# Down products of a gated-MoE block: which operand stays in TensorE, and where the sums stand

## The chip, the cores and the metric

The kernel runs on one core of a Trainium2 chip. A core has TensorE (PE in the rows: matmul; PEld: its weight loads), VectorE (DVE), ScalarE (ACT), GpSimd (POOL) and SyncE (SP), which work side by side and are ordered only by semaphores. The metric is the device time of one execution in microseconds; the median of several runs counts. One execution was also taken with a profile; its rows carry times from the start of the profiled span.

## The reference

For 2 sequences of 1024 tokens of width 128, the input is normalised to `xn`. Two attention layers (one global and causal, one with a window of 32 tokens) give `s`. Beside them a mixture-of-experts layer with 8 experts and a hidden size of 256 gives `y`. The output is `x + s * silu(y)`. The part that the change touches is the end of the expert layer:

```python
act = (up + 1.0) * gate * jax.nn.sigmoid(SWIGLU_ALPHA * gate)
out = jnp.einsum('nei,edi->ned', act, down_proj) + down_proj_bias
y = jnp.einsum('ned,ne->nd', out, combine.astype(out.dtype))
...
g = _silu(_L0_ffn_ref(...))
x = x + s * g
```

## The kernel before

All engines walk one list of steps that `schedule()` writes out by hand; each engine's program picks the steps that concern it, in that order. Up to about 178 us the list holds the projections, the routing and the global attention. Then comes the expert layer with the local attention laid between its steps; the change lies there.

**The expert loop.** The 2048 tokens are handled in 4 groups g of 512 (`CH`). A group has 16 steps r: 8 experts times 2 halves of the hidden size. Over all, step n = 16 g + r runs from 0 to 63, and each step has two halves in the list, ("F", n, 0) and ("F", n, 1). In half 0 TensorE forms the gate product of step n (three fp16 matmuls of 512 columns, L809) in one of three rotating PSUM banks (`RING`); in half 1 the up product (three more, L809) and then the down product of step n - 3 (`DOWN_LAG`). ScalarE reads the gate product with Silu (L938). VectorE evacuates the up product (L1293), multiplies the Silu's result by the routing weight (L1302) and both together (L1305). Their result is `up[:, m % 4, :]`, 128 hidden units on partitions by 512 tokens, fp32, and lies in the buffer `P`, by whose name the rows call it.

**The down product** (L837) keeps the weights `dnT[:, r, :]` (128x128, fp32) in TensorE and moves the 512 tokens of `up` through it. It adds into bank `Y`, with the 128 output features on partitions and the tokens along the bank. The group's first product (L835) adds the down bias times the routing weights, with only 8 rows in use. In the trace each fp32 product is two records of LDWEIGHTS and two of MATMUL.

**The way back of a group** is the step Y, in two parts. Part 0: ScalarE copies the bank to `yT` in SBUF (L945). Part 1, two halves of the list later: TensorE transposes `yT` in four pieces into bank `LO` (L849), so that tokens are on partitions, and ScalarE applies Silu on the way to `YS` (L954; the rows call it `pair_gt` or `pair_eq`). Bank `LO` is shared with the last projections and the local attention's values, so the transposes wait for whoever reads it (`value_bank_evacuated`, L547 to L553). TensorE may start the next group's sum as soon as L945 has read the bank. The last group is done in two halves of 256 columns. VectorE then multiplies by `x` and adds the input (L1315, L1316), and SyncE stores (L522).

**The local attention** is laid in eight blocks between the expert steps, at halves 14, 28, 42, 56, 72, 86, 100 and 114. In each, TensorE forms scores (L750, L752), ScalarE takes four exponentials (L921), and the values (L769), two transposes (L786, L791) and the projection (L796) follow. Exp and Silu are in different function tables of ScalarE, so each block has one ACT_TABLE_LOAD ahead of its exponentials and one ahead of the next Silu. Copy needs none. The way back of group 0 falls at halves 37 and 39, of group 1 at 69 and 71, of group 2 at 101 and 103 (right behind the exponentials of the block at 100), and group 3's at the end.

Of the kernel before, what the change touches and what calls it, by code (L numbers as in the profile page):

```python
# [18 lines left out]
B, S, D = 2, 1024, 128  # L19
# [60 lines left out]
def schedule():  # L80
# [127 lines left out]
    for g in range(B * NCH - 1):  # L208
        end = 2 * ((g + 1) * E * IT + DOWN_LAG)
        beside[end - 1].append(("Y", g, 0))  # L210
        beside[end + 1].append(("Y", g, 1))
    for g, at in ((0, SECOND_LOCAL + 6), (1, SECOND_LOCAL + 9), (2, SECOND_LOCAL + 2 * PAIR_HALVES + 9)):
        beside[at].append(("O", g))
    for n in range(B * HU + DOWN_LAG):
        for half in range(2):
            steps += [("F", n, half)] + beside[2 * n + half]
    steps += [("Y", B * NCH - 1, 0), ("Y", B * NCH - 1, 1), ("O", B * NCH - 1)]
    return steps, chain


def gated_attention_moe_kernel(nc, hidden, n1, n2, g_wq, g_kvd, g_ku, g_vu, g_wo, l_wq, l_wk, l_wv, l_wo,
# [8 lines left out]
    with ctx:  # L230
        def sb(name, shape, dt=fp32):
            return ctx.enter_context(nc.sbuf_tensor(name, shape, dt))

        def sem(name):
            return ctx.enter_context(nc.semaphore(name))
# [67 lines left out]
        up = P[:, 2, :].rearrange("p (a b) -> p a b", b=CH)  # L303
        yT = sb("yT", [128, CH])
        hides = yT[:, 0:64].bitcast(fp16)
        query = yT[:, 64:96].bitcast(fp16)
        YS = [pair_gt[:, :], pair_eq[:, :]]
# [28 lines left out]
        def chain_bank(step):  # L336

            return SIDE if step < NU + 2 else TURN

        def result_bank(g, i):  # L340

            return (LO, TURN)[i] if g == B * NCH - 1 else LO

        def result_parts(g):

            n = 2 if g == B * NCH - 1 else 1
            return [(i, slice(i * CH // n, (i + 1) * CH // n)) for i in range(n)]
# [70 lines left out]
        s_dn = sem("down_done")  # L418
        s_ys = sem("y_evacuated")
        s_yt = sem("y_transposed")  # L420
        s_yd = sem("y_gated")
# [111 lines left out]
        def _(pe):  # L533
            values_out = [0]
            tokens_out = [0]
            heads_out = [0]
            results_out = [0]
            side_read = [(s_pe_, 6)]
# [6 lines left out]
            def value_bank_evacuated():  # L545

                pe.wait_ge(s_o, B * T + values_out[0])  # L547
                if tokens_out[0]:
                    pe.wait_ge(s_xts, tokens_out[0])
                if heads_out[0]:  # L550
                    pe.wait_ge(s_pev, heads_out[0])
                if results_out[0]:
                    pe.wait_ge(s_yd, results_out[0])  # L553

# [244 lines left out]
            def ffn(n, part):  # L799
# [25 lines left out]
                if n >= DOWN_LAG and part == 1:  # L825
                    m = n - DOWN_LAG
                    g, r = divmod(m, E * IT)
                    if r == 0 and g > 0:
                        pe.wait_ge(s_ys, g)
                    if m == 0:  # L830
                        pe.wait_ge(s_wts, 4)
                        pe.wait_ge(*side_read[0])
                    if r == 0:
                        c = g % NCH
                        nc.tensor.matmul(Y, dnb[:, :], wT[:, g // NCH, c * CH:(c + 1) * CH], start=True, stop=False)  # L835
                    pe.wait_ge(s_a, m + 1)
                    nc.tensor.matmul(Y, dnT[:, r, :], up[:, m % 4, :], start=False, stop=r == E * IT - 1).then_inc(s_dn, 1)  # L837

            def y_back(g, k):
                if k == 1:  # L840
                    for i, at in result_parts(g):
                        pe.wait_ge(s_ys, g + i + 1)
                        if i == 0:
                            value_bank_evacuated()
                            results_out[0] = g + 1
                        else:
                            pe.wait_ge(s_x1, B * T + NPAIRS)
                        for x0 in range(at.start, at.stop, 128):
                            last = nc.tensor.transpose(result_bank(g, i)[:, x0:x0 + 128], yT[:, x0:x0 + 128], ident)  # L849
                        last.then_inc(s_yt, 1)  # L850

            steps = {"P": first_weights, "Q": qkv, "R": router, "G": global_step, "PV": values_step, "S": local_scores, "L": local_step, "F": ffn, "Y": y_back,
                     "W": weights, "V": low_weights, "K": keep_busy}
# [6 lines left out]
        def _(act):  # L860
# [79 lines left out]

            def y_back(g, k):
                if k == 0:
                    act.wait_ge(s_dn, (g + 1) * E * IT)
                    for i, at in result_parts(g):
                        nc.scalar.activation(yT[:, at], Y[:, at], ACT.Copy).then_inc(s_ys, 1)  # L945
                else:
                    c = g % NCH
                    if g == 0:
                        act.wait_ge(s_cw, B)
                    if c == 0 and g > 0:  # L950
                        act.wait_ge(s_st, g * 16)
                    for i, at in result_parts(g):
                        act.wait_ge(s_yt, g + i + 1)
                        nc.scalar.activation(YS[c][:, at], result_bank(g, i)[:, at], ACT.Silu).then_inc(s_yd, 1)  # L954

# [415 lines left out]
```

## Time and profile before

| | us |
|---|---|
| median of 3 runs | 386.77 (385.36 to 387.63) |
| profiled execution, its own time | 385.07 |
| its span, first to last instruction | 383.3 |

So 1.8 us of the profiled execution lie around its span, and the median of the runs is 1.7 us above the profiled one. In a timeline row the first number is the start and the second the length of what is merged in the row. For a TensorE row the end of a matmul overlaps the start of the next, so the time that a matmul occupies the array is read from the start of one row to the start of the next.

### The profile page before, as it was taken

The page shows a single profiled execution, that of the slowest core. Times are in us where ns is not written, and L with a number is a line of the kernel's source. Part 1 is how long each engine was busy: PE and PEld are TensorE (multiplying, and loading weights), DVE is VectorE, ACT ScalarE, POOL GpSimd, SP SyncE. Part 2 cuts the span into 40 slices and gives each one's busy share as a digit, 9 for nine tenths or more (in the row PEclk, how much of TensorE's full clock was granted, in tenths as well). Part 3 has the DMA queues.
Part 4 walks back from the last instruction along what each step waited for, and adds up shares of the span by engine and source line. Part 5 has one row for each costly group of instructions (what it writes and reads, how often), then busy time and mean ns, then how long its engine had stood idle before and what let it go on. Part 6 is the DMA issues. An engine that isn't in the chain of part 4 may idle for free.

```text
span 383.3 us, 6160 instructions
## 1 busy us (share of the span) xinstructions
PE 347.8 (91%) x2181; PEld 157.7 (41%) x2181; DVE 299.3 (78%) x731; ACT 243.1 (63%) x306; POOL 10.3 (3%) x26
## 2 busy tenths in 40 slices
PE   1888889999999998999999799997999999999995
PEld 1652233233223223333554445644455454545451
DVE  5886977776674775787999997799985896858774
ACT  1689899999998999993363362633636355452631
POOL 6300000000000000000000000000000000000000
PEclk9999999999999999999999999999999999999998
DMA  5940360030002037104203242030132420301000
GB/s 148 311 108 2 50 240 3 0 70 2 0 20 51 2 127 169 12 15 70 15 6 109 34 83 78 3 94 17 26 60 41 153 94 3 109 0 29 1 2 27
DMA packets 54430, 22.84 MB, mean 60 GB/s; under 512 B 40128, under 2 KB 50032, under 8 KB 54144
## 3 DMA queue, kind: packets, MB, share of 16 engines
q1 hardware_dynamic: 54400, 22.44, 23.4%
q8 instruction: 18, 0.29, 0.3%
q14 instruction: 12, 0.10, 0.1%
HBM read 13.16 MB, written 1.11 MB: 37 GB/s over the span
## 4 chain that ended last, share of the span: by engine, by line
PE 68%; DVE 14%; ACT 12%; issue 5%; DMA 1%; DVEq 0%; ACTq 0%
PE ps L809 18%; PE ps L690 13%; PE ps L837 11%; ACT P L910 6%; PE ps L677 5%; PE ps L769 3%; PE ps L630 3%; PE ps L660 2%; ACT L938 2%; PE ps L702 2%; ACT P L938 2%; PE ps L719 1%; PE ps L752 1%; PE ps L750 1%; ACT P L921 1%
## 5 line engine op out<-in xcount | busy, mean ns | idle before, releaser
L910 ACT ACTIVATE P<-ps 128x1024 f32<-128x1024 f32 x144 | 134.9, 1047 | 9.0 <-PE ps L677 8.4
L938 ACT ACTIVATE P<-ps,gub 128x512 f32<-128x512 f32 x64 | 43.2, 686 | 65.4 <-PE ps L809 62.8
L690 PE MATMUL ps<-P,v 128*32 128x512 f32 x576 | 76.7, 605 | 1.1 <-DVE oT L1263 0.9
L837 PE MATMUL ps<-P,dnT 128*128 128x512 f32 x128 | 65.7, 596 | 0.1
L1293 DVE TENSOR_SCALAR P<-ps,gub 128x512 f32<-128x512 f32 x64 | 47.8, 746 | 16.5 <-PE ps L809 16.5
L809 PE MATMUL ps<-xh,guh 128*128 128x512 f16 x128 | 48.7, 380 | 4.5 <-ACT P L938 4.4
L1302 DVE SCALAR_TENSOR_TENSOR P<-P,wb 128x512 f32<-128x512 f32 x64 | 43.8, 684 | 6.3 <-ACT P L938 6.1
L809 PE MATMUL ps<-xl,guh 128*128 128x512 f16 x128 | 48.5, 379 | 0.0
L809 PE MATMUL ps<-xh,gul 128*128 128x512 f16 x128 | 48.5, 379 | 0.0
L1305 DVE SCALAR_TENSOR_TENSOR P<-P 128x512 f32<-128x512 f32 x64 | 44.3, 692 | 2.2
L677 PE MATMUL ps<-qkT 32*128 32x512 f16 x288 | 28.5, 383 | 4.3 <-ACT P L910 3.9
L837 PEld LDWEIGHTS ps<-P,dnT 128*128 128x128 f32 x128 | 23.8, 190 | 12.7 <-issue 2.8
L677 PEld LDWEIGHTS ps<-qkT 32*128 32x128 f16 x288 | 8.0, 90 | 50.3 <-ACT P L910 47.4
L809 PEld LDWEIGHTS ps<-xh,guh 128*128 128x128 f16 x128 | 12.5, 98 | 22.2 <-issue 10.1
L928 ACT ACTIVATE oT<-ps 128x512 f32<-128x512 f32 x8 | 4.8, 597 | 24.3 <-PE ps L774 24.3
L921 ACT ACTIVATE P<-ps 128x512 f32<-128x512 f32 x32 | 17.4, 595 | 3.5 <-PE ps L752 3.4
L809 PEld LDWEIGHTS ps<-xl,guh 128*128 128x128 f16 x128 | 12.5, 98 | 15.2 <-issue 10.9
L809 PEld LDWEIGHTS ps<-xh,gul 128*128 128x128 f16 x128 | 12.5, 98 | 15.1
L690 PEld LDWEIGHTS ps<-P,v 128*32 128x32 f32 x576 | 11.3, 108 | 13.8 <-issue 4.4
L1263 DVE COPY oT<-ps 128x512 f32<-128x512 f32 x16 | 11.0, 690 | 6.3 <-PE ps L690 6.3
L938 ACT ACT_TABLE_LOAD x9 | 11.5, 1283 | 5.3 <-PE ps L690 5.1
L750 PE MATMUL ps<-outside,far 128*128 128x256 f16 x64 | 14.8, 273 | 0.0
(155 smaller groups left out, 426.1 us busy)
## 6 DMA issues: line engine op xcount, KB each, us to landing
wb<-combine_rows SPq DMA_DIRECT2D x8, 1024.0 KB, 5.7
P<-_L_ffn_gate_up_proj_dram SPq DMA_DIRECT2D x4, 512.0 KB, 6.6
vb<-kz SPq DMA_DIRECT2D x2, 1024.0 KB, 5.6
xs<-in_L_attn_hidden_dram SPq DMA_DIRECT2D x4, 256.0 KB, 3.9
P<-in_L_ffn_down_proj_dram SPq DMA_DIRECT2D x1, 1024.0 KB
qkT<-stk SPq DMA_TRANSPOSE x32, 2.5
kz<-qkT SPq DMA_DIRECT2D x16, 32.0 KB, 2.0
vb<-v SPq DMA_DIRECT2D x32, 9.0 KB, 1.9
```

What stands on the lines that cost most here:

```text
L630: last = nc.tensor.matmul((PR0, PR1)[i][:, j * n:(j + 1) * n], xT[:, (2 * i + j) * 128:(2 * i + j + 1) * 128], wproj[ph][:, :], start=True ...
L677: last = nc.tensor.matmul(banks[c], kT[32 * c:32 * c + 32, b, kt * 128:(kt + 1) * 128], qT[32 * c:32 * c + 32, b, :, t * 128:(t + 1) * 128 ...
L690: last = nc.tensor.matmul(OB[32 * c:32 * c + 32, :], v[:, b, kt, c, :], P[:, u % 4, c * 512:(c + 1) * 512], start=first, stop=u in ENDS)
L750: nc.tensor.matmul(s[:, i * J * QW:(i + 1) * J * QW], far[:, :], band, start=True, stop=False)
L809: last = nc.tensor.matmul(RING[m % 3], w[:, 4 * e + quarter, :], src[:, b, x0:x0 + CH], start=(w, src) == (guh, xh), stop=w is gul)
L837: nc.tensor.matmul(Y, dnT[:, r, :], up[:, m % 4, :], start=False, stop=r == E * IT - 1).then_inc(s_dn, 1)
L910: nc.scalar.activation(P[:, u % 4, part * 1024:(part + 1) * 1024], PAIR[(2 * u + part) % 3], ACT.Exp, scale=EXP_SCALE).then_inc(s_ex, 1)
L921: nc.scalar.activation(local_p(lt)[:, 2 * half:2 * half + 2, :, :].rearrange("p a j q -> p (a j q)"), LS[n % 2], ACT.Exp, scale=EXP_SCALE) ...
L938: nc.scalar.activation(act_in[:, n % 4, :], RING[(2 * n) % 3], ACT.Silu, scale=ALPHA / ACC, bias=gub[:, e, i:i + 1]).then_inc(s_gs, 1)
L1293: nc.vector.tensor_scalar(up[:, n % 4, :], RING[(2 * n + 1) % 3], gub[:, e, IT + i:IT + i + 1], ACC * (1.0 + LIMIT), ALU.add, ALU.min).the ...
L1302: nc.vector.scalar_tensor_tensor(a, a, SILU_MAX, wb[:, r // IT, :], ALU.min, ALU.mult).then_inc(s_gw_, 1)
L1305: nc.vector.scalar_tensor_tensor(up[:, m % 4, :], up[:, m % 4, :], ACC * (1.0 - LIMIT), a, ALU.max, ALU.mult).then_inc(s_a, 1)
```

## The change

The down product swaps its operands. For each 128 of the 512 tokens, that part of `up` (128x128) is loaded into TensorE and the weights `dnT[:, r, :]` (128x128) move through it; so one product with 512 moving columns becomes four with 128. The bias product is cut in the same way. The sum in bank `Y` then has tokens on partitions, as the output needs it, and ScalarE reads it there with Silu. The copy to `yT`, the transposes and the second part of step Y are gone; the one part that is left stands where the copy stood. TensorE starts the next group's sum when that Silu has read the bank (`s_yd` in place of `s_ys`), and bank `LO` is not used for it any more. Two small masks that lay in `yT` get a buffer of their own.

```diff
@@ schedule @@
-        beside[end - 1].append(("Y", g, 0))
-        beside[end + 1].append(("Y", g, 1))
+        beside[end - 1].append(("Y", g))
...
-    steps += [("Y", B * NCH - 1, 0), ("Y", B * NCH - 1, 1), ("O", B * NCH - 1)]
+    steps += [("Y", B * NCH - 1), ("O", B * NCH - 1)]
@@ TensorE @@
-                if results_out[0]:
-                    pe.wait_ge(s_yd, results_out[0])
...
                     if r == 0 and g > 0:
-                        pe.wait_ge(s_ys, g)
+                        pe.wait_ge(s_yd, g)
...
-                        nc.tensor.matmul(Y, dnb[:, :], wT[:, g // NCH, c * CH:(c + 1) * CH], start=True, stop=False)
+                        for i in range(CH // 128):
+                            nc.tensor.matmul(Y[:, i * 128:(i + 1) * 128], wT[:, g // NCH, c * CH + i * 128:c * CH + (i + 1) * 128], dnb[:, :],
+                                             start=i == 0, stop=False, skip_group_check=True)
                     pe.wait_ge(s_a, m + 1)
-                    nc.tensor.matmul(Y, dnT[:, r, :], up[:, m % 4, :], start=False, stop=r == E * IT - 1).then_inc(s_dn, 1)
-
-            def y_back(g, k):
-                if k == 1:
-                    for i, at in result_parts(g):
-                        pe.wait_ge(s_ys, g + i + 1)
-                        if i == 0:
-                            value_bank_evacuated()
-                            results_out[0] = g + 1
-                        else:
-                            pe.wait_ge(s_x1, B * T + NPAIRS)
-                        for x0 in range(at.start, at.stop, 128):
-                            last = nc.tensor.transpose(result_bank(g, i)[:, x0:x0 + 128], yT[:, x0:x0 + 128], ident)
-                        last.then_inc(s_yt, 1)
+                    for i in range(CH // 128):
+                        last = nc.tensor.matmul(Y[:, i * 128:(i + 1) * 128], up[:, m % 4, i * 128:(i + 1) * 128], dnT[:, r, :], start=False,
+                                                stop=r == E * IT - 1, skip_group_check=True)
+                    last.then_inc(s_dn, 1)
@@ ScalarE @@
-            def y_back(g, k):
-                if k == 0:
-                    act.wait_ge(s_dn, (g + 1) * E * IT)
-                    for i, at in result_parts(g):
-                        nc.scalar.activation(yT[:, at], Y[:, at], ACT.Copy).then_inc(s_ys, 1)
-                else:
-                    c = g % NCH
-                    if g == 0:
-                        act.wait_ge(s_cw, B)
-                    if c == 0 and g > 0:
-                        act.wait_ge(s_st, g * 16)
-                    for i, at in result_parts(g):
-                        act.wait_ge(s_yt, g + i + 1)
-                        nc.scalar.activation(YS[c][:, at], result_bank(g, i)[:, at], ACT.Silu).then_inc(s_yd, 1)
+            def y_back(g):
+
+                c = g % NCH
+                act.wait_ge(s_dn, (g + 1) * E * IT)
+                if g == 0:
+                    act.wait_ge(s_cw, B)
+                if c == 0 and g > 0:
+                    act.wait_ge(s_st, g * 16)
+                for i, at in result_parts(g):
+                    nc.scalar.activation(YS[c][:, at], Y[:, at], ACT.Silu).then_inc(s_yd, 1)
```

On TensorE, at the way back of group 0 (halves 39 and 40; L835 is the bias product of group 1, L837 a down product, L630 a projection, L791 a transpose of the local attention, L849 the transposes of `yT`), this stands before:

```order
L835 MATMUL ps<-wT,dnb 128x512 [waits y_evacuated]
L837 MATMUL ps<-P,dnT 128x512 [waits act_done]
L630 MATMUL ps<-wproj_l,xT 128x192 [waits xT_written,projection_evacuated,o_evacuated]
L630 MATMUL ps<-wproj_l,xT 128x192
L791 MATMUL ps<-k,on 128x128 [waits o_normalised]
L791 MATMUL ps<-k,on 128x128
L849 MATMUL ps<-k,yT 128x128 [waits xT_written,projection_evacuated,o_evacuated,y_evacuated]
L849 MATMUL ps<-k,yT 128x128 x3
L809 MATMUL ps<-xh,guh 128x512 [waits up_evacuated]
```

and this in the changed kernel, whose lines have other numbers (L826 bias, L830 down, L799 gate and up):

```order
L826 MATMUL ps<-dnb,wT 128x128 [waits y_gated]
L826 MATMUL ps<-dnb,wT 128x128 x3
L830 MATMUL ps<-dnT,P 128x128 [waits act_done]
L830 MATMUL ps<-dnT,P 128x128 x3
L620 MATMUL ps<-wproj_l,xT 128x192 [waits xT_written,projection_evacuated,o_evacuated]
L620 MATMUL ps<-wproj_l,xT 128x192
L781 MATMUL ps<-k,on 128x128 [waits o_normalised]
L781 MATMUL ps<-k,on 128x128
L799 MATMUL ps<-xh,guh 128x512 [waits up_evacuated]
```

Behind the transposes of the local attention the next gate product now follows at once; the transposes of `yT` and their wait for the readers of bank `LO` are gone.

On ScalarE, behind the exponentials of the local block at half 100 (`local_scores_done`), where the way back of group 2 stands, before:

```order
L921 ACTIVATE P<-ps 128x512 [waits local_scores_done,local_pv_done]
L921 ACTIVATE P<-ps 128x512 [waits local_scores_done]
L945 ACTIVATE yT<-ps 128x512 [waits down_done]
L938 ACT_TABLE_LOAD [waits act_done]
L938 ACTIVATE P<-ps,gub 128x512 [waits gate_done]
L954 ACTIVATE pair_gt<-ps 128x512 [waits y_transposed,result_stored]
```

and in the changed kernel (L903 the exponentials, L932 the Silu of bank `Y`, L920 the Silu of the gate products):

```order
L903 ACTIVATE P<-ps 128x512 [waits local_scores_done,local_pv_done]
L903 ACTIVATE P<-ps 128x512 [waits local_scores_done]
L932 ACT_TABLE_LOAD [waits result_stored]
L932 ACTIVATE pair_gt<-ps 128x512 [waits down_done]
L920 ACTIVATE P<-ps,gub 128x512 [waits act_done,gate_done] x2
```

The table load of the Silu has moved ahead of the instruction that reads bank `Y`. The number of table loads is the same. VectorE's and SyncE's orders are unchanged.

## Rows read from the trace of the kernel before

**Rows 1.** The page: busy time and share of the span by engine.

```profile
PE 347.8 (91%) x2181; PEld 157.7 (41%) x2181; DVE 299.3 (78%) x731; ACT 243.1 (63%) x306; POOL 10.3 (3%) x26
```

**Rows 2.** Stretches: PE, PEld, DVE, ACT, POOL busy, clock, DMA share, GB/s.

```profile
188.30:223.30 35.00, 32.35 (x157) 17.04 (x156) 33.72 (x65) 16.23 (x23) 0.00 (x0) 1.00 0.22 50
...
255.30:265.20 9.90, 7.95 (x33) 3.65 (x31) 9.45 (x23) 2.09 (x4) 0.00 (x0) 1.00 0.35 105
265.20:376.80 111.60, 108.25 (x537) 56.97 (x537) 89.50 (x152) 53.24 (x75) 0.00 (x0) 1.00 0.17 45
```

**Rows 3.** Timeline of TensorE: one down product, as it stands in most steps.

```profile
255.09 1.02 PE L837 MATMUL ps<-P,dnT 128*128 128x512 f32 x2
255.94 0.38 PE L809 MATMUL ps<-xh,guh 128*128 128x512 f16 x1
```

**Rows 4.** Timeline of TensorE: two fp32 products of 128 moving columns.

```profile
286.01 0.61 PE L796 MATMUL ps<-wo_l,onT 128*128 128x128 f32 x4
286.45 0.38 PE L809 MATMUL ps<-xh,guh 128*128 128x512 f16 x1
```

**Rows 5.** All weight loads of line 796: shortest, median, longest in ns.

```profile
L796 PEld LDWEIGHTS ps<-wo_l,onT x32: 186/191/192, 217.4 to 374.6; 128*128 128x128 f32 x32
```

**Rows 6.** Timeline of TensorE: the transposes of group 1.

```profile
289.85 0.60 PE L849 MATMUL ps<-k,yT 128*128 128x128 f32 x4
290.29 0.38 PE L809 MATMUL ps<-xh,guh 128*128 128x512 f16 x1
```

**Rows 7.** Timeline of TensorE around the way back of group 0.

```profile
235.43 1.12 PE L835 MATMUL ps<-wT,dnb 8*128 8x512 f32 x2
236.48 1.13 PE L837 MATMUL ps<-P,dnT 128*128 128x512 f32 x2
...
238.09 0.38 PE L791 MATMUL ps<-k,on 128*128 128x128 f32 x2
239.06 0.63 PE L849 MATMUL ps<-k,yT 128*128 128x128 f32 x4 [0.59 <-DVE v L1143]
```

**Rows 8.** Timeline of ScalarE around the way back of group 2.

```profile
336.12 1.09 ACT L921 ACTIVATE P<-ps 128x512 f32<-128x512 f32 x2 [0.44 <-PE ps L752]
337.09 0.60 ACT L945 ACTIVATE yT<-ps 128x512 f32<-128x512 f32 x1
337.71 1.28 ACT L938 ACT_TABLE_LOAD   x1
```

**Rows 9.** Timeline of TensorE at the same place.

```profile
337.75 1.12 PE L835 MATMUL ps<-wT,dnb 8*128 8x512 f32 x2 [0.64 <-ACT yT L945]
```

**Rows 10.** Timeline of VectorE: where it idled for TensorE.

```profile
223.30 0.75 DVE L1293 TENSOR_SCALAR P<-ps,gub 128x512 f32<-128x512 f32 x1 [0.37 <-PE ps L809]
...
241.02 0.75 DVE L1293 TENSOR_SCALAR P<-ps,gub 128x512 f32<-128x512 f32 x1 [0.45 <-PE ps L809]
...
255.29 0.75 DVE L1293 TENSOR_SCALAR P<-ps,gub 128x512 f32<-128x512 f32 x1 [0.48 <-PE ps L809]
```

**Rows 11.** Timeline of TensorE: waits for VectorE, and for ScalarE in a local block.

```profile
217.36 0.71 PE L796 MATMUL ps<-wo_l,onT 128*128 128x128 f32 x4 [1.98 <-DVE onT L1279]
...
265.17 0.71 PE L796 MATMUL ps<-wo_l,onT 128*128 128x128 f32 x4 [1.95 <-DVE onT L1279]
...
297.80 0.39 PE L809 MATMUL ps<-xh,guh 128*128 128x512 f16 x1 [0.65 <-ACT P L938]
```

**Rows 12.** Groups by line: down products between 188.3 and 217.36 us.

```profile
L837 PE MATMUL ps<-P,dnT 128*128 128x512 f32 x20 | 10.2, 592 | 0.0
```

**Rows 13.** Groups by line: down products between 255.2 and 265.2 us.

```profile
L837 PE MATMUL ps<-P,dnT 128*128 128x512 f32 x8 | 4.1, 592 | 0.0
```

**Rows 14.** Timeline of all engines: the end.

```profile
376.78 1.13 PE L837 MATMUL ps<-P,dnT 128*128 128x512 f32 x2
377.94 0.66 ACT L945 ACTIVATE yT<-ps 128x256 f32<-128x256 f32 x2 [4.23 <-PE ps L837]
...
378.86 0.66 ACT L954 ACTIVATE pair_eq<-ps 128x256 f32<-128x256 f32 x2 [0.25 <-PE ps L849]
```

More of the change, by code:

```diff
@@ L303, in gated_attention_moe_kernel @@
         up = P[:, 2, :].rearrange("p (a b) -> p a b", b=CH)
-        yT = sb("yT", [128, CH])
-        hides = yT[:, 0:64].bitcast(fp16)
-        query = yT[:, 64:96].bitcast(fp16)
+        masks = sb("masks", [128, CH // 2])
+        hides = masks[:, 0:64].bitcast(fp16)
+        query = masks[:, 64:96].bitcast(fp16)
         YS = [pair_gt[:, :], pair_eq[:, :]]
@@ L338, in chain_bank @@
             return SIDE if step < NU + 2 else TURN
-        def result_bank(g, i):
-            return (LO, TURN)[i] if g == B * NCH - 1 else LO
         def result_parts(g):
@@ L418, in gated_attention_moe_kernel @@
         s_dn = sem("down_done")
-        s_ys = sem("y_evacuated")
-        s_yt = sem("y_transposed")
         s_yd = sem("y_gated")
@@ L536, in _ @@
             heads_out = [0]
-            results_out = [0]
             side_read = [(s_pe_, 6)]
@@ L834, in ffn @@
                         c = g % NCH
-                        nc.tensor.matmul(Y, dnb[:, :], wT[:, g // NCH, c * CH:(c + 1) * CH], start=True, stop=False)
+                        for i in range(CH // 128):
+                            nc.tensor.matmul(Y[:, i * 128:(i + 1) * 128], wT[:, g // NCH, c * CH + i * 128:c * CH + (i + 1) * 128], dnb[:, :],
+                                             start=i == 0, stop=False, skip_group_check=True)
                     pe.wait_ge(s_a, m + 1)
-                    nc.tensor.matmul(Y, dnT[:, r, :], up[:, m % 4, :], start=False, stop=r == E * IT - 1).then_inc(s_dn, 1)
-            def y_back(g, k):
-                if k == 1:
-                    for i, at in result_parts(g):
-                        pe.wait_ge(s_ys, g + i + 1)
-                        if i == 0:
-                            value_bank_evacuated()
-                            results_out[0] = g + 1
-                        else:
-                            pe.wait_ge(s_x1, B * T + NPAIRS)
-                        for x0 in range(at.start, at.stop, 128):
-                            last = nc.tensor.transpose(result_bank(g, i)[:, x0:x0 + 128], yT[:, x0:x0 + 128], ident)
-                        last.then_inc(s_yt, 1)
-            steps = {"P": first_weights, "Q": qkv, "R": router, "G": global_step, "PV": values_step, "S": local_scores, "L": local_step, "F": ffn, "Y": y_back,
+                    for i in range(CH // 128):
+                        last = nc.tensor.matmul(Y[:, i * 128:(i + 1) * 128], up[:, m % 4, i * 128:(i + 1) * 128], dnT[:, r, :], start=False,
+                                                stop=r == E * IT - 1, skip_group_check=True)
+                    last.then_inc(s_dn, 1)
+            steps = {"P": first_weights, "Q": qkv, "R": router, "G": global_step, "PV": values_step, "S": local_scores, "L": local_step, "F": ffn,
                      "W": weights, "V": low_weights, "K": keep_busy}
```

## The prediction

> **What bounds the kernel now.** I read the page first. TensorE is busy 91% of the span, VectorE 78%, ScalarE 63% [rows 1]. Shares don't say who is waited for, so I cut the expert part into stretches [rows 2]; the granted clock is 1.00 in all of them, the upper of its two levels, 2.4 GHz. From 265 to 377 us TensorE has work in 108.3 of 111.6 us and VectorE in 89.5: TensorE sets the pace. From 188 to 223 us VectorE has work in 33.7 of 35.0 us, and from 255 to 265 in 9.5 of 9.9: there VectorE sets it, and TensorE has in each of these stretches a wait of 2 us for VectorE's copy `onT` [rows 11]. VectorE's own waits for TensorE at 223.30 and 255.29 [rows 10] mark where one regime passes into the other. The third kind of wait is ScalarE's: in each local block TensorE waits for the Silu behind a table load, 0.65 us in the block shown [rows 11]. So a microsecond of TensorE counts in full between 217 and 255 and after 265, and not in the two VectorE stretches.
>
> **The down products.** Now one product goes from 255.09 to 255.94 [rows 3]; with the rounding of two starts that is 0.85 or 0.86 us, of which I take the second: two passes of 512 columns, 0.43 each. Afterwards it is four products of two passes, eight passes of 128 columns, each with a weight load of its own. The nearest rows are the projection's: the same types, the same 128x128 load, four passes from 286.01 to 286.45, 0.11 each [rows 4]. By the columns alone a pass would be a quarter of 0.43, 0.107; with the rounding of the rows the projection's can be 0.1125. I take 0.1115: eight make 0.89, 0.035 us more than now. The bounds are 0.107 (nothing more) and 0.120 (0.10 more), since no row has eight such passes in line.
>
> The loads themselves last 191 ns [rows 5], longer than a pass, yet the four passes follow one another at 110: the loads run beneath each other and beneath the passes. The Trainium skill, "TensorE: Matmul & The Clock Gate", Part 3, says under "What overlaps and what doesn't" that a weight load overlaps a running matmul only when it goes to another row group. By that rule each pass would pay for its load; the rows named here, whose loads all use the same 128 rows, speak against it.
>
> Of the 64 products, 10 lie between 188.3 and 217.4 us (20 records, two a product) [rows 12] and 4 between 255.2 and 265.2 [rows 13]; their extra time goes into the waits of 2 us for VectorE. In six local blocks after 223 us one product lies between the scores that release ScalarE and TensorE's wait for it [rows 11], so six more are covered. The last three are counted with the end. On the path are 64 - 10 - 4 - 6 - 3 = 41, times 0.035: **+1.4 us**. If the covers were gone, it would be 61 x 0.035 = 2.1.
>
> **The bias products.** A group's first product takes 1.05 us from 235.43 to 236.48 [rows 7], of which 0.86 are its two passes and the rest is the change to 8 rows and back, which stays. Cut in four it costs the same 0.035 more. Three are on the path: **+0.1 us**. Bound below: nothing; above, if each of the four paid the change of rows again, 3 x 0.2 for each, 1.8 us in all; I take the low end, as the second pass of the product now follows the first without it.
>
> **The transposes.** Four of them take 0.44 us, from 289.85 to 290.29 [rows 6]. Three groups have them between other work of TensorE, in stretches where it counts: **-1.3 us**.
>
> **The wait for bank LO.** In group 0 TensorE comes out of the transposes of L791 at 238.09 + 0.22 = 238.31 and stands until 239.06, because VectorE must first have read the last projection from `LO` [rows 7]. The gate product that is next in line needs only evacuations of earlier steps. What is late next is VectorE: it is at work until 241.02 - 0.45 = 240.57 [rows 10], and TensorE's up product will be ready for it 1.2 us earlier (this term and the transposes) than its 241.0 of now. VectorE can't take it up before 240.57, but TensorE may be a step ahead of it, and in this stretch VectorE has room to catch up: up to 255 us it has idle time left before further evacuations, the last of it 0.48 us [rows 10]. So the wait goes: **-0.75 us**. Groups 1 and 2 have no such wait.
>
> **The Silu in place of the copy.** Two reads of 256 columns take 0.66 us with Copy and 0.66 with this Silu [rows 14]; so I count none for groups 0 and 1, where the function table is already Silu's. Group 2 is another matter. There the copy stands right behind four exponentials. They end at 336.12 + 1.09 = 337.21; Copy has no need of another table, so it went at once and was done at 337.69, and TensorE, which was waiting for it, began at 337.75 [rows 8, 9]. The table load of 1.28 us came after. In the changed order the load comes first: 337.21 + 0.02 + 1.28 = 338.51, and the Silu, 0.60 long like the copy, ends at 339.11. TensorE has nothing else in its queue ahead of the bias product, and it is strictly in order behind it. **+1.4 us**. What is queued on ScalarE behind it is the gate's Silu, which moves from 339.00 to 339.10: nobody is waiting for it, as TensorE comes to the bank that it frees only two products after the bias. The bounds: 0 would need TensorE to be late itself by 1.4 us, 1.5 with the Silu's second wait. A TensorE pause of 2.1 us arises; the two of 2 us at 217 and 265 left the clock at 1.00 [rows 2], so I count nothing for it.
>
> **The end.** The last down product starts at 376.78 and ScalarE's copy at 377.94; its transposes and the second reading bring the Silu to 378.86 [rows 14]. Afterwards the Silu is what starts, at 377.94 plus 0.04 for eight passes in place of two. Everything behind it (VectorE's two operations for each half, the stores) keeps its length: **-0.9 us** (0.92 - 0.04).
>
> **The sum.** 1.4 + 0.1 - 1.3 - 0.75 + 1.4 - 0.9 = -0.05. The profiled execution's 385.07 stays 385.0; the median of the runs lies 1.7 above it, so I predict 386.8 - 0.0 = **386.8 us**. Four gains and costs of about a microsecond each cancel; 0.5%, or 1.9 us, is about what a measurement of this kernel can tell from no change.
>
> **The rivals.**
>
> A, slower: the passes don't keep the pace of the projections. Eight loads in a row, with the freshly written `up` as the stationary side, may back up where four don't. The point from which this makes the kernel slower by over 0.5% is (1.95 / 41 + 0.89) / 8 = 0.117 us a pass. At 0.120 it is 41 x 0.10 = 4.1 in place of 1.4: 389.5 us. For it: loads of 191 ns against passes of 110. Against: the fourth pass of the projection is as fast as the second. Chance 0.14.
>
> B, far slower: a load is not hidden at all. A load then adds its 0.107 to each pass (the quarter of 0.43, 128 columns at the same pace), 0.86 us a product; with 64 products 55 us, less the 5 us that the waits for VectorE and ScalarE swallow: some 436 us. Rows 4 exclude it for four passes. This is the overlap rule of the Trainium skill's TensorE page, taken at its word. Chance 0.02.
>
> C, faster: the price at group 2 isn't paid, because TensorE or the scores ahead of the exponentials are late there for another reason, or because the passes cost only what their columns do. One of the two gives 385.4, which is no change; both give -0.05 - 1.4 - 1.4 = -2.9, 384.0 us. For it: in the changed kernel TensorE arrives at the block at another time. Against: the exponentials wait for TensorE's own scores [rows 8], so ScalarE's chain moves along with it. Chance 0.10 for both, 0.14 for one of them.
>
> D, the forecast: all terms within a few tenths, 386.8 us, 385.4 to 388.2. Chance 0.60 (with the single case of C, 0.74 within 0.5%).
>
> The change does what it says in order and number of products, and no further table load or wait appears on VectorE, so there is no rival of that kind.
>
> **The range.** It reaches from C's 384.0, drawn in by half a microsecond, to A's 389.5: 384.4 to 389.5. That leaves out B, the outer part of A and of C, and takes in both bounds of the passes. Faster 0.10, within 0.5% 0.74, slower 0.16.
>
> **What would show it.** In the changed profile: the four down products of a step, start to start of what surrounds them, 0.89 us; no wait between L781 and L799 near 238 us; the pause ahead of the bias product of group 3 grown from 0.64 to some 2.1 us, released by ScalarE's L932, with a table load ahead of that; VectorE's stretches as long as before; about 0.9 us less from the last down product to the first multiplication by `x`. The prediction is wrong in its main term if the passes are above 0.117 us, and wrong in its picture if TensorE shows a new wait for VectorE after 240 us.

## The result, and the profile after

| us | before | changed |
|---|---|---|
| median of 20 executions | 385.31 (385.00 to 387.63) | 388.48 (385.21 to 390.33) |
| profiled execution, its own time | 385.07 | 386.66 |
| its span | 383.3 | 384.9 |

The changed kernel is slower: ratio 1.0066, 95% interval 1.0044 to 1.0088, some 2.5 us. That is clear of the noise, and small. The time lies in the stated range (384.4 to 389.5), 1.7 us above the 386.8 that was forecast as no change. What was not foreseen is the shape of the numbers. The 20 executions of the changed kernel stand in four groups: one at 385.2, four at 386.7, nine at 388.4, six at 390.1. Those of the kernel before stand in two: twelve at 385.2, eight at 386.8 or a little more. The steps are about 1.7 us, and with each step up in the changed kernel the execution's mean granted clock of TensorE falls: 0.999, 0.995, 0.991, 0.987. One of the twelve executions of the kernel with swapped operands, below, took 449.75 us at a mean clock of 0.758; it was in a slower state and is counted nowhere.

**Where a step comes from.** The profiled execution of the changed kernel has one. Stretches of it (busy time of PE, PEld, DVE, ACT, POOL, then granted clock, DMA share, GB/s):

```profile
223.30:255.30 32.00, 30.83 (x222) 22.61 (x221) 26.63 (x53) 14.97 (x22) 0.00 (x0) 1.00 0.21 46
255.30:264.80 9.50, 7.68 (x53) 5.69 (x51) 9.06 (x22) 2.06 (x3) 0.00 (x0) 1.00 0.32 86
264.80:268.20 3.40, 3.40 (x15) 1.93 (x14) 3.30 (x7) 1.51 (x2) 0.00 (x0) 0.51 0.00 0
268.20:380.00 111.80, 107.23 (x759) 78.70 (x758) 86.09 (x146) 50.55 (x72) 0.00 (x0) 1.00 0.19 45
```

For 3.4 us the granted clock is at its lower level, 1.2 GHz; everywhere else in the expert part it is at 2.4. TensorE's timeline at that place:

```profile
264.35 0.81 PE L786 MATMUL ps<-wo_l,onT 128*128 128x128 f32 x4 [1.82 <-DVE onT L1257]
264.96 0.63 PE L799 MATMUL ps<-xh,guh 128*128 128x512 f16 x1
265.38 0.63 PE L799 MATMUL ps<-xl,guh 128*128 128x512 f16 x1
265.81 0.63 PE L799 MATMUL ps<-xh,gul 128*128 128x512 f16 x1
...
268.31 0.38 PE L799 MATMUL ps<-xl,guh 128*128 128x512 f16 x1
268.53 0.38 PE L799 MATMUL ps<-xh,gul 128*128 128x512 f16 x1
```

The fall comes right behind the pause of 1.82 us in which TensorE waits for VectorE's `onT`. Gate products start 0.43 us apart in place of 0.22, so 3.4 us of full work take twice the time that they need, and 1.7 us are lost. The profiled execution of the kernel before has the same pause (1.95 us, 265.17 in [rows 11]) and happened to have no fall behind it.

**The terms of the sum.** All of them can be read from the same trace. A down product goes from 254.27 to 255.16, 0.89 us, against 0.85 to 0.86 in [rows 3]:

```profile
254.27 1.05 PE L830 MATMUL ps<-dnT,P 128*128 128x128 f32 x8
255.16 0.38 PE L799 MATMUL ps<-xh,guh 128*128 128x512 f16 x1
```

The weight loads, four times as many, last as long as those of [rows 5]. TensorE was idle ahead of these products at one place only, for 0.2 us, and that was a wait for VectorE:

```profile
L830 PEld LDWEIGHTS ps<-dnT,P x512: 186/192/192, 186.5 to 380.1; 128*128 128x128 f32 x171
L830 PE MATMUL ps<-dnT,P x512: 272/275/377, 186.5 to 380.2; 128*128 128x128 f32 x171
```

The bias product and the way back of group 0 answer to [rows 7]. From L826 to L830 it is 1.08 us, against 1.05, and the next gate product follows the transposes of the local attention at once (238.61); the 0.75 us of waiting and the four transposes are gone. After 240 us TensorE has no wait for VectorE that it did not have before.

```profile
235.66 1.15 PE L826 MATMUL ps<-dnb,wT 8*128 8x128 f32 x8
236.74 1.16 PE L830 MATMUL ps<-dnT,P 128*128 128x128 f32 x8
...
238.39 0.38 PE L781 MATMUL ps<-k,on 128*128 128x128 f32 x2
238.61 0.38 PE L799 MATMUL ps<-xh,guh 128*128 128x512 f16 x1
```

ScalarE at the way back of group 2 answers to [rows 8]: the table load now comes between the exponentials and the instruction that reads bank `Y`,

```profile
337.23 1.08 ACT L903 ACTIVATE P<-ps 128x512 f32<-128x512 f32 x2 [0.47 <-PE ps L742]
338.33 1.28 ACT L932 ACT_TABLE_LOAD   x1
339.62 0.60 ACT L932 ACTIVATE pair_gt<-ps 128x512 f32<-128x512 f32 x1
```

and TensorE's wait for it has grown from 0.64 us in [rows 9] to 2.06:

```profile
340.27 1.15 PE L826 MATMUL ps<-dnb,wT 8*128 8x128 f32 x8 [2.06 <-ACT pair_gt L932]
```

At the end the last down product starts at 379.30, where its first load does, and the multiplication by `x` at 380.99, 1.69 us later. Before, the last down product started at 376.78 [rows 14] and the multiplication at 379.34, 2.56 us later. The difference is 0.87 us. Before:

```profile
379.34 0.43 DVE L1315 TENSOR_TENSOR pair_eq<-pair_eq,x 128x256 f32<-128x256 f32 x1 [2.61 <-ACT pair_eq L954]
```

In the changed kernel:

```profile
379.30 0.97 PEld L830 LDWEIGHTS ps<-dnT,P 128*128 128x128 f32 x8 [0.25 <-DVE P L1283]
380.50 0.66 ACT L932 ACTIVATE pair_eq<-ps 128x256 f32<-128x256 f32 x2 [4.30 <-PE ps L830]
380.99 0.43 DVE L1293 TENSOR_TENSOR pair_eq<-pair_eq,x 128x256 f32<-128x256 f32 x1 [1.74 <-ACT pair_eq L932]
```

In the kernel before, ScalarE came to its Silu only at 378.86, 0.92 us after its copy [rows 14].

So every term that this trace shows is about as it was sized. The executions without a fall are at 385.2 (changed, only one of 20) and 385.0 to 385.4 (before): without the clock, the change is worth next to nothing either way. The runs with fillers below say so with more executions.

### The profile page after: what moved, and what is told of

It reads as the page before. It is cut to its first block, busy times and chain, and to the rows that moved or that the text cites. A ratio compares the mean times of both kernels' runs of the same rounds, so it can differ in the third digit from the quotient of the medians.

```text
span 384.9 us, 6928 instructions
## 1 busy us (share of the span) xinstructions
PE 349.3 (91%) x2573; PEld 197.2 (51%) x2573; DVE 299.6 (78%) x731; ACT 240.7 (63%) x301; POOL 10.3 (3%) x26
## 4 chain that ended last, share of the span: by engine, by line
PE 64%; DVE 17%; ACT 10%; issue 6%; DMA 1%; DVEq 0%; ACTq 0%
PE ps L799 16%; PE ps L680 13%; PE ps L830 10%; ACT P L892 6%; PE ps L667 5%; PE ps L620 3%; PE ps L759 3%; PE ps L650 2%; DVE P L1280 2%; ACT L920 2%; PE ps L692 2%; DVE P L1271 2%; PE ps L709 1%; PE ps L742 1%; PE ps L740 1%
## 5 line engine op out<-in xcount | busy, mean ns | idle before, releaser
L920 ACT ACTIVATE P<-ps,gub 128x512 f32<-128x512 f32 x64 | 43.2, 686 | 75.2 <-PE ps L799 72.2
L830 PEld LDWEIGHTS ps<-dnT,P 128*128 128x128 f32 x512 | 66.6, 191 | 8.9 <-DVE P L1283 0.2
L830 PE MATMUL ps<-dnT,P 128*128 128x128 f32 x512 | 67.8, 276 | 0.1
L799 PE MATMUL ps<-xh,guh 128*128 128x512 f16 x128 | 49.1, 384 | 4.2 <-ACT P L920 4.2
L799 PE MATMUL ps<-xl,guh 128*128 128x512 f16 x128 | 48.8, 381 | 0.0
L799 PE MATMUL ps<-xh,gul 128*128 128x512 f16 x128 | 48.8, 381 | 0.0
L799 PEld LDWEIGHTS ps<-xh,gul 128*128 128x128 f16 x128 | 12.6, 98 | 15.4 <-issue 0.5
L903 ACT ACTIVATE P<-ps 128x512 f32<-128x512 f32 x32 | 17.4, 594 | 4.5 <-PE ps L742 4.4
L799 PEld LDWEIGHTS ps<-xh,guh 128*128 128x128 f16 x128 | 12.6, 99 | 13.9 <-ACT P L920 7.8
L740 PE MATMUL ps<-outside,far 128*128 128x256 f16 x64 | 15.6, 282 | 0.0
L742 PE MATMUL ps<-qkT,kz 128*128 128x256 f16 x64 | 15.6, 282 | 0.0
L799 PEld LDWEIGHTS ps<-xl,guh 128*128 128x128 f16 x128 | 12.6, 99 | 4.7
```

The lines of the kernel that those rows point to most:

```text
L740: nc.tensor.matmul(s[:, i * J * QW:(i + 1) * J * QW], far[:, :], band, start=True, stop=False)
L742: last = nc.tensor.matmul(s[:, i * J * QW:(i + 1) * J * QW], kz[:, b, 4 * t + 2 * half + i, :], qT[:, b, :, at:at + QW], start=False, stop ...
L799: last = nc.tensor.matmul(RING[m % 3], w[:, 4 * e + quarter, :], src[:, b, x0:x0 + CH], start=(w, src) == (guh, xh), stop=w is gul)
L830: last = nc.tensor.matmul(Y[:, i * 128:(i + 1) * 128], up[:, m % 4, i * 128:(i + 1) * 128], dnT[:, r, :], start=False, stop=r == E * IT - ...
L903: nc.scalar.activation(local_p(lt)[:, 2 * half:2 * half + 2, :, :].rearrange("p a j q -> p (a j q)"), LS[n % 2], ACT.Exp, scale=EXP_SCALE) ...
L920: nc.scalar.activation(act_in[:, n % 4, :], RING[(2 * n) % 3], ACT.Silu, scale=ALPHA / ACC, bias=gub[:, e, i:i + 1]).then_inc(s_gs, 1)
```

## The experiments

The theory: TensorE's clock falls, in some executions, behind a pause of about 2 us (1.82 to 2.06 us in the traces), and each time costs 1.7 us; the change adds a third such pause (2.06 us ahead of group 3's bias product) to the two that were there, at 217 and 265 us. A filler, below, is a matmul whose result nobody reads, put ahead of such a wait so that TensorE is not idle in it. Rivals: the new products, with their many loads, make falls more frequent behind any pause; or the falls have nothing to do with the pauses. The kernel before was measured again beside the experiments; its 20, 31, 23 and 17 executions in four jobs had a step in 8, 18, 13 and 6. In the table, "steps" counts for each execution how many times 1.7 us it lies above the lowest level, and "lowest level" is that of executions without a fall. Where no execution was without one, it is taken from the clock or from a run with fillers. For the kernel before with the third pause it is the sum 385.05 + 1.4, and the profiled execution bears it out (below).

| kernel | empty pauses over 1.8 us | lowest level, us | executions with 0, 1, 2, 3, 4 steps | mean |
|---|---|---|---|---|
| before, all jobs | 2 | 385.0 to 385.4 | 46, 45, 0, 0, 0 | 0.49 |
| changed | 3 | 385.2 | 1, 4, 9, 6, 0 | 2.0 |
| operands swapped only | 2 | 386.5 | 9, 2, 0, 0, 0 | 0.18 |
| new way back only | 3 | 383.5 | 0, 4, 3, 3, 2 | 2.25 |
| before, with the third pause | 3 | 386.5 | 0, 3, 2, 1, 0 | 1.67 |
| changed, group 2 by copy | 2 | 383.5 | 3, 7, 2, 0, 0 | 0.92 |
| changed, fillers at the third pause | 2 | 385.0 | 4, 7, 1, 0, 0 | 0.75 |
| changed, fillers at the first two | 1 | 385.0 | 4, 5, 3, 0, 0 | 0.92 |
| changed, fillers at all three | 0 | 385.0 | 8, 0, 0, 0, 0 | 0 |
| before, fillers at its two | 0 | 385.1 | 12, 0, 0, 0, 0 | 0 |
| new way back only, fillers at three | 0 | 383.5 | 4, 0, 0, 0, 0 | 0 |
| changed, group 2 by copy, fillers at two | 0 | 383.5 to 384.0 | 6, 0, 0, 0, 0 | 0 |

**The operands alone.**

```diff
 (in the kernel before)
-                    nc.tensor.matmul(Y, dnT[:, r, :], up[:, m % 4, :], start=False, stop=r == E * IT - 1).then_inc(s_dn, 1)
+                    for i in range(CH // 128):
+                        last = nc.tensor.matmul(Y[:, i * 128:(i + 1) * 128], up[:, m % 4, i * 128:(i + 1) * 128], dnT[:, r, :], start=False,
+                                                stop=r == E * IT - 1, skip_group_check=True)
+                    last.then_inc(s_dn, 1)
...
```

(the bias product likewise)

> The kernel before with the operands of the down and bias products swapped, and nothing else: the sum is still copied, transposed and read by Silu (the output is therefore not the reference's). Theory 1 (the pauses let TensorE's clock fall; each fall costs 1.7 us; the third, new pause of 2.2 us is what adds falls): two pauses of 2 us as before, so as few falls as before (about 0.5 in an execution), and only the longer passes show: +1.4 us, 386.7 us. Theory 2 (the new products themselves make a fall behind a pause of the same length more frequent): +1.4 us and more than one fall in an execution, 387.5 to 389 us, in steps of 1.7 us.

Measured: median 386.57, nine of eleven executions at 386.5 to 386.7, 1.45 us above the kernel before's lowest level of 385.05. The swap costs what the sum says for products and bias (1.4 + 0.1), and falls are even rarer than before (2 in 11 executions, against 18 in 31 of the kernel before in the same job). The first rival, theory 2, falls: new products don't make the clock fall more often behind the same two pauses.

**The way back alone.**

```diff
 (in the changed kernel)
-                    for i in range(CH // 128):
-                        last = nc.tensor.matmul(Y[:, i * 128:(i + 1) * 128], up[:, m % 4, i * 128:(i + 1) * 128], dnT[:, r, :], start=False,
-                                                stop=r == E * IT - 1, skip_group_check=True)
-                    last.then_inc(s_dn, 1)
+                    nc.tensor.matmul(Y, dnT[:, r, :], up[:, m % 4, :], start=False, stop=r == E * IT - 1).then_inc(s_dn, 1)
...
```

(the bias product likewise)

> The changed kernel with the old operand order of the down and bias products (512 moving columns): Silu reads the bank, no copy, no transposes, a table load ahead of the Silu of group 2 (the sums have features on partitions, so the output is not the reference's). By the sum of the prediction -1.3 - 0.75 + 1.4 - 0.9 = -1.55 us without the clock. Theory 1: it has the third pause, so the falls are as many as in the changed kernel (about 2 in an execution, against 0.45): -1.55 + 2.6 = +1.1 us. Theory 2: as few falls for each pause as before (0.22), 0.7 in an execution: -1.55 + 0.4 = -1.1 us.

Measured: median 386.79, with executions at 385.1, 386.8, 388.5 and 390.4. At first sight the lowest, 385.1, is that of the kernel before, as if the way back were worth nothing. But its clock is 0.995, where an execution of either kernel without a fall has 0.996 to 1.000, and the profiled execution, at 386.8, shows two falls. Stretches of it, columns as above:

```profile
265.10:268.50 3.40, 3.40 (x14) 2.17 (x12) 3.33 (x7) 2.89 (x4) 0.00 (x0) 0.51 0.00 0
268.50:340.20 71.70, 67.70 (x332) 34.91 (x330) 56.09 (x96) 35.12 (x50) 0.00 (x0) 1.00 0.27 65
340.20:343.60 3.40, 3.40 (x7) 1.26 (x7) 0.93 (x2) 0.00 (x0) 0.00 (x0) 0.51 0.00 0
```

The second is behind the third pause, which with the old operands is as long as with the new:

```profile
339.19 1.12 PE L825 MATMUL ps<-wT,dnb 8*128 8x512 f32 x2 [2.06 <-ACT pair_gt L927]
340.24 1.22 PE L827 MATMUL ps<-P,dnT 128*128 128x512 f32 x1
```

Two falls below 386.8 is 383.4, the 1.55 us that the sum gives. Whether that is so the run with fillers has to say (below). The falls, 2.25 an execution, come with the new way back, which brings the third pause, and not with the operands.

**Group 2 by copy.**

```diff
 (in the changed kernel, schedule and ScalarE)
         beside[end - 1].append(("Y", g))
+        if g == 2:
+            beside[end + 1].append(("YS", g))
...
+                if g == 2:
+                    nc.scalar.activation(YS[c], Y, ACT.Copy).then_inc(s_ys, 1)
+                    return
...
+            def y_silu(g):
+                act.wait_ge(s_ys, 1)
+                nc.scalar.activation(YS[g % NCH], YS[g % NCH], ACT.Silu).then_inc(s_yd, 1)
```

(TensorE waits for `s_ys` ahead of group 3)

> The changed kernel, but group 2's bank is first copied (no table needed) and Silu is applied in SBUF one step later, behind the table load that the gate's Silu needs anyway. Both theories: the pause ahead of group 3's bias product shrinks from 2.2 to 0.8 us, -1.4 us. Theory 1: the falls go back to about 0.5 in an execution, another -2.6 us, 384.5 us. Theory 2: two sites remain with 0.67 falls each, 1.3 in an execution, -1.2 us, 386 us.

Measured: median 385.24, ratio 0.9965 (0.9945 to 0.9985), lowest level 383.55. That is 1.65 us below the changed kernel's one execution at 385.2; against the 385.0 that the runs with fillers give it, and between the two kernels with every pause filled (385.02 and 383.69, medians), it is 1.3 to 1.45 us, the table load's 1.4. TensorE's wait is back at the 0.64 of [rows 9], since the copy runs ahead of the load:

```profile
335.50 1.09 ACT L906 ACTIVATE P<-ps 128x512 f32<-128x512 f32 x2 [0.47 <-PE ps L745]
336.47 0.60 ACT L935 ACTIVATE pair_gt<-ps 128x512 f32<-128x512 f32 x1
337.09 1.28 ACT L923 ACT_TABLE_LOAD   x1
```

```profile
337.12 0.59 PE L829 MATMUL ps<-dnb,wT 8*128 8x128 f32 x3 [0.64 <-ACT pair_gt L935]
```

Steps went from 2.0 to 0.92 an execution. That lies between what the two theories said, and no theory here says why two pauses have 0.92 in this kernel and 0.18 in the one with swapped operands, which was measured in the same job.

**Fillers at all three pauses.**

```diff
 (in the changed kernel, TensorE)
                 if k == "project":
+                    if r in (0, 2):
+                        pe.wait_ge(s_lex, 4 * r + 4)
+                        for i in range(8):
+                            nc.tensor.matmul(LS[0], far[:, :], guh[:, 0:4, :], start=True, stop=True)
                     pe.wait_ge(s_ons, p + 1)
...
+                    if r == 0 and g == 3:
+                        value_bank_evacuated()
+                        for i in range(8):
+                            nc.tensor.matmul(LO, far[:, :], guh[:, 0:4, :], start=True, stop=True)
                     if r == 0 and g > 0:
                         pe.wait_ge(s_yd, g)
```

> The changed kernel with 8 fp16 products of 512 columns (0.216 us each, 1.7 us) into an idle bank ahead of each of the three waits of 2 us (the projections of local blocks 0 and 2, the bias product of group 3); their results are read by nobody. If the clock falls because TensorE pauses, none is left: every execution at 385.2 us, the time of the changed kernel's fastest run, clock 0.999, 3 us below its median. If the falls have to do with the products and not with the pauses, they stay at about 2 in an execution, 388.5 us.

Measured: median 385.02, all eight between 384.95 and 385.23. The products are work for nothing, TensorE still waits for the same instructions (0.1 to 0.3 us are left of each wait), and the step is gone from every execution. The pause of the first timeline, filled:

```profile
262.36 1.89 PE L787 MATMUL ps<-guh,far 128*128 128x512 f16 x8
264.35 0.71 PE L790 MATMUL ps<-wo_l,onT 128*128 128x128 f32 x4
264.90 0.38 PE L803 MATMUL ps<-xh,guh 128*128 128x512 f16 x1
```

The projection starts at 264.35 as it did without fillers; what follows is at the upper clock. So it is TensorE's idleness that lets the clock fall. With the next run, the whole difference between the two kernels is in the falls.

**The kernel before with fillers.** The first four of the added lines above, those at `r in (0, 2)`.

> The kernel before with the same fillers at its two waits of 2 us and nothing else. It had a fall in 18 of its 31 executions of the first job (385.0 or 386.8 us). If the pauses are the cause, all executions come at 385.0 us, 1 us below its mean. If not, the two groups stay.

Measured: median 385.08, all twelve between 385.03 and 385.30; ratio to the kernel before 0.9975 (0.9960 to 0.9991). The kernel before had falls too. The median of three executions that the prediction began from, 386.77, is one with a step.

**The way back alone, with fillers at all three.**

> The new way back with the old 512-column products (output has features on partitions, so it is not the reference's) and fillers ahead of all three waits: without falls it should show the bare terms -1.3 (transposes) - 0.75 (bank LO) + 1.4 (table load) - 0.9 (end) = -1.55 us against 385.0: 383.4 us in every execution. Its executions without fillers stood at 385.1, 386.8, 388.5 and 390.4; if the lowest of them had no fall, the terms would sum to nothing and this run would be at 385.1.

Measured: 383.46 to 383.72, median 383.47. The four terms that have to do with the way back sum to -1.6 us against 385.08, as worked out (-1.55). The lowest executions without fillers, at 385.1, did have a fall.

**Fillers at the third pause only, and at the first two only.** The two parts of the diff above, one each.

> The changed kernel with fillers ahead of group 3's bias product only. The wait itself stays (the fillers hide in it). If the third pause makes most of the 2 falls an execution, what is left is 0.5 to 0.9 and the time 386.1 to 386.9 us. If the other two have become worse as well, more than 1 fall stays, 387 us and above.

> The changed kernel with fillers ahead of the first two waits of 2 us only (local blocks 0 and 2); the third pause, ahead of group 3's bias product, stays empty. The changed kernel had 2.0 falls of 1.7 us an execution, and with the third pause filled 0.75. If falls add up pause by pause, 1.25 are left, so some executions must show two steps from this one pause: 385.0, 386.7 and 388.5 us, median 386.7 to 388.5. If a pause can cost one step at most, none is above 386.8.

Measured: median 386.64 with the third pause filled, 0.75 steps an execution left; median 386.73 with the first two filled, 0.92 left. Together 1.67, against 2.0 with all three empty: near enough to say that pauses add up, too few executions (12 each) to say that they do so exactly. Three executions with one pause left stand at 388.3 to 388.4, two steps above 385.0. One pause can therefore cost two steps.

**The kernel before with the third pause.**

```diff
 (in the kernel before, ScalarE)
-                        nc.scalar.activation(yT[:, at], Y[:, at], ACT.Copy).then_inc(s_ys, 1)
+                        nc.scalar.activation(yT[:, at], Y[:, at], ACT.Silu if g == 2 else ACT.Copy).then_inc(s_ys, 1)
```

> The kernel before with one function changed: group 2's bank is evacuated by Silu in place of Copy, which brings the table load ahead of it, as in the changed kernel (the later Silu is then applied a second time, so the output is not the reference's). Operands, transposes and all else as before. The load alone: 385.05 + 1.4 = 386.5 us. If the third pause is what adds the falls, they come as more steps of 1.7 us than the 0.57 an execution of the kernel before: median 388.2 or above. If the new operands or the missing transposes are needed for that, the median is 386.5 or 388.2 with no execution above.

Measured: median 388.99, six executions at 388.2 (three), 389.8 (two) and 391.6; ratio 1.0093 (1.0060 to 1.0126). One function name, which only moves a table load ahead of the reading of a bank, lengthens TensorE's wait from 0.64 to 2.06 us, and on top of 386.5 brings between one and three steps. No new operand, no missing transpose is needed. Its profiled execution shows the double step. TensorE's timeline and the stretches around it:

```profile
339.17 1.86 PE L835 MATMUL ps<-wT,dnb 8*128 8x512 f32 x2 [2.06 <-ACT yT L945]
340.97 1.22 PE L837 MATMUL ps<-P,dnT 128*128 128x512 f32 x1
```

```profile
330.00:339.40 9.40, 7.34 (x40) 4.35 (x39) 6.24 (x10) 7.00 (x10) 0.00 (x0) 1.00 0.23 68
339.40:346.20 6.80, 6.80 (x14) 2.68 (x14) 1.38 (x2) 1.58 (x3) 0.00 (x0) 0.50 0.00 0
346.20:356.00 9.80, 9.80 (x52) 4.91 (x51) 7.34 (x13) 2.66 (x4) 0.00 (x0) 1.00 0.01 2
```

TensorE is at work without a break from 339.2 on, and still the clock stays at its lower level for 6.8 us. At half speed 6.8 us lose 3.4, two steps; this execution's 389.85 less 3.4 is 386.45, the level of 386.5 that the table takes.

**Where the falls are.** The first pause, at 217 us, is empty in seven of the profiled executions (before, changed, operands only, way back only, before with the third pause, group 2 by copy, fillers at the third), and in none does the clock fall behind it. Behind the second, at 264 to 265.5 us, it falls in three of the same seven (changed, way back only, fillers at the third pause); behind the third in two of the four that have it empty (way back only, before with the third pause). The runs with fillers always fill the first two together, so no run shows that the first one costs anything.

**The best of it.** The changed kernel with group 2 by copy and fillers at the two pauses that are left.

> Group 2 by copy and later Silu, and 8 filler products ahead of the projections of local blocks 0 and 2, the two waits of 2 us that are left. If falls of the clock come from the pauses alone, no execution has one: all at 383.5 us, the fastest executions of the kernel with the copy, and below the kernel before in all its executions (385.0). If fillers only help at the third pause, some executions stay 1.7 us above that.

Measured: median 383.69 (383.54 to 384.01, six executions), ratio to the kernel before 0.9938 (0.9917 to 0.9959). It is ahead of the kernel before by 1.4 us where neither has a fall, and by 2.4 us by the ratio. The kernel before can have the fillers too; 1.4 us is what the new way back, the operands and the copy are worth together.

## Why the prediction was right and where it was wrong

**Right in its terms.** Products and bias +1.5: measured +1.45 (operands alone). The four terms of the way back, -1.55: measured -1.6 (with fillers). The table load's own +1.4: a wait longer by 1.42, and 1.3 to 1.45 less when it was removed. All together -0.05: the two kernels with every pause filled are at 385.02 and 385.08. The covers were not tried one by one. A sum of 2.1 for the products, without them, would not fit the 1.45, and VectorE's second stretch took up what it should: the wait behind it shrank from 1.95 to 1.82 us, and four products at 0.035 are 0.14. Rival C falls as well: the price at group 2 was paid, and a pass cost more than its columns' 0.107.

**The rule on weight loads.** The Trainium skill, "TensorE: Matmul & The Clock Gate", Part 3, has loads overlap a running matmul only across row groups. The trace does not agree: a product of eight passes with eight loads of 192 ns took 0.89 us, and all 64, with the bias products, cost 1.45 us more than before. The loads are hidden though they all use the same 128 rows. Rival B falls, and rival A with it, as a pass takes 0.111 us.

**Wrong in one step: the clock.** The step is "the two of 2 us at 217 and 265 left the clock at 1.00 [rows 2], so I count nothing for it". The rows were right and the reading was not: they are one execution, and 45 of 91 executions of the same kernel have a fall. The changed kernel had 1.5 falls more an execution, 2.5 us, more than any term of the sum. Most of that is the third pause: filling it took away 1.25 falls (2.0 to 0.75), and adding it to the kernel before brought 1.2 (0.49 to 1.67). The rest, some 0.3, is not assigned. It was the same table load that the prediction had priced at 1.4 us; with its falls the price was about 3.5, by which the mean of the kernel before rose when the load was moved there (385.8 to 389.3).

**Wrong in the base.** That the median of the runs "lies 1.7 above" the profiled execution was carried over as a constant. It was itself a step: two of the three executions had a fall and the profiled one had none. The median of this kernel is little of a base at all, as half its executions stand on each level: it was 385.31, 386.77, 386.83 and 385.32 in the four jobs. With the 385.31 of the result as base, the same sum would have given 385.3 and the same range 382.9 to 388.0, and 388.48 lies outside that. That the range held the time is luck: a base that was a step too high, and the upper end of rival A, which was there for another reason. The forecast of no change within 0.5% did not hold for the ratio, 1.0066, though the low end of its interval (1.0044) would allow it; "slower" had 0.16, and for a cause that did not occur.

## What to carry to other kernels

Price a new wait of TensorE twice: for its length, and for what the clock does after it. Look at the times of many executions before reading one profile; equal steps in them, with the mean clock going down in step, say that a thing happens in some executions that the profiled one may not show. Where a bank is handed back through an instruction that needs another function table, read it with one that needs none and do the rest later; and where a wait of TensorE can't be shortened, a few matmuls in it whose results nobody reads can be worth more than they look: 1.0 us on the mean of the kernel before (ratio 0.9975), and 3.4 us on that of the changed one (388.4 to 385.1).

## What the runs showed of the hardware that I had not expected

- The granted clock falls behind a pause and not in it. In the five falls of the traces it came 0.25 to 1.2 us after TensorE had resumed (0.5 us after 264.35 in the changed kernel, 0.25 us after 339.17 in the kernel before with the third pause). It stayed low for 3.4 us, in one trace for 6.8, with TensorE at work throughout. The Trainium skill, "TensorE: Matmul & The Clock Gate", Part 1, says that activity releases the throttle. The rows agree in that the clock came back while TensorE was at work, and only then: it had been at work again for 3.9 us (264.35 to 268.25) in the changed kernel, and for 7.1 us (339.17 to 346.25) in the longest case.
- A pause of 1.8 to 2.1 us is long enough, and it is enough only in some executions: from 0.18 falls for two pauses (operands alone) to 0.92 for two (group 2 by copy) and 0.92 for one (fillers at the first two). Length does not explain it: the pause at 265 us lasts 1.82 or 1.83 us with 0.18 falls (operands alone), with 0.75 (fillers at the third) and with 0.92 (group 2 by copy). It ends at 265.53, 264.55 and 264.30 us in these three, and at 265.17 in the kernel before, with 0.49; so the earlier kernels have more falls, but no run moved the pause alone. What makes one kernel's more costly than another's stayed open.
- The shorter waits, 0.56 to 0.65 us for ScalarE in seven local blocks, never showed a step: the four kernels whose longer pauses were all filled kept them, and had none in 30 executions.
